# Order of the first stage: z's split, the gates and the weight splits on VectorE and GpSimd, front products, load of the last expert

## Chip, cores and metric

One Trainium2 chip, eight cores, one sequence of 256 rows on each; the weights are read by every core. The time is that of the device in microseconds, for the slowest core. A profile shows one execution, on whose slowest core the page is made.

## What is computed

Width 128, 8 experts of hidden size 512, everything in float32. `_L0_ffn_ref` is attention followed by a mixture of experts in which every expert is computed for every row.

```python
def ffn(x):
    q, k, v = x @ Wq + bq, x @ Wk + bk, x @ Wv + bv
    attn = softmax(einsum('bqh,bkh->bqk', q, k) / sqrt(128))
    x = x + einsum('bqk,bkh->bqh', attn, v) @ Wo + bo
    gates = softmax(x @ Wg + bg)
    hmid = relu(einsum('bsh,ehd->bsed', x, W1) + b1)
    eout = einsum('bsed,edh->bseh', hmid, W2) + b2
    return x + einsum('bse,bseh->bsh', gates, eout)

x = x + 0.5 * ffn(layernorm(x))
x = x + retrieval(layernorm(x))      # scores of earlier rows times powers of a decay
x = x + 0.5 * ffn(layernorm(x))
```

## The kernel before

The two runs of ffn are phases k = 0 and 1. In a phase, `attention(k)` leaves z (the row block after attention, transposed: 128 partitions by 256 columns) in `zF`, the first half by VectorE and then the second. The experts follow as 16 pairs p of hidden blocks, two pairs to an expert. Pair p has an up product (W1 by z), a relu on ScalarE, and a down product (W2 by the relu's result), which TensorE does LAG = 4 pairs later. TensorE's loop is therefore: up(p), at p = 3 the transpose of the gates (`gates_T`, L423), down(p - 4). Four banks take the up results, so up(p) needs the bank of pair p - 4.

Products are of two kinds. In phase 0 the first four pairs and the last down product are "whole": one float32 product of `wraw` (L346 up, L395 down). All others are split in three: every operand is a high part (a cast to fp32r, `whi`, `zhi`, `hhi`) and a low part (what is left, `wlo`, `zlo`, `hlo`), and TensorE adds lo by hi, hi by hi and hi by lo (L359, L360, L365 up; L407, L408, L411 down). Up from pair 4 on needs `zlo`, `whi` and `wlo` of its expert.

Who does what in phase 0:

- SP issues the loads in order: x, attention weights, experts 0 to 6 (0.5 MB each). It then waits for the transposed gates `gT`, stores them, waits for the store, loads them back broadcast to all partitions (`gbc`, two halves of 0.5 MB), and only then loads expert 7 and the shapes of the decay.
- ScalarE: both casts of expert 2 (L501, one for W1 and one for W2), then for each pair the relu (L544), behind that of pair 0 the gates' exponential (L555), behind that of pair 2 the copy of the transposed gates (L559), further casts of weights by a table (`CASTS_AT`), and from pair 7 on the cast `hhi` (L551). All in one queue, written out by hand.
- GpSimd: after small work, the low parts of the weights (L851), experts 2 to 6, two instructions each, each after ScalarE's cast. It then waits for expert 7's load, issues two casting loads of experts 0 and 1, and splits 7, 0 and 1.
- VectorE: z; two small operations of the retrieval (L800, L804); `gate_shift` (lg L691, nlmx L694, lsh L696); `split_z` (zhi L666, zlo L668); `residual` (facc L672); in pair 0 `gate_sum` (lsm, lrc) and `gate_norm` (gts L707); `hi` of pairs 4 to 6 (L679); `lo` of pairs 4 to 14 (hlo L686); from pair 8 on `gate` (L716, needs `gbc`) and `add`.

TensorE's front: 15 products of zeros (`fill`, L280), the transposes of x (L466), the product wvT by wo and that of wo and the bias (L471, L473; they need the attention weights and the parameters), the transposes of u (L288), two fills, then q and k, scores (L305) and so on.

Of the kernel before, what the change touches and what calls it, by code (L numbers as in the profile page):

```python
# [8 lines left out]
ALU = mybir.AluOpType  # L9
# [4 lines left out]
P = 128  # L14
SEQ = 256
TL = SEQ // P
NE = 8
# [11 lines left out]
NH = 6  # L29
WARM = 15  # L30

FILL = {"xT": 0, "uT": 14, "q": 2, "probs": 8, "context": 2, "up": 4, "retrieval": 2}


COL_B1 = 0
# [7 lines left out]


GATES_T_AT = (3, 4)
GATES_EVAC_AT = (2, 2)
GATE_AT = (8, 9, 10, 11, 12, 14)
GATE_HALVES = 2

# [9 lines left out]
NF = 6  # L59

W_HALF = PAIR * P
CASTS_FIRST = ((2, 0), (2, 1))
CASTS_AT = {0: ((3, 0),), 1: ((3, 1),), 2: ((4, 0), (4, 1)), 3: ((5, 0),), 4: ((5, 1),),
            5: ((6, 0),), 6: ((6, 1),), 9: ((7, 0),), 10: ((7, 1),)}
DMA_CASTS = (0, 1)
LOADS_FIRST = 7
DPOW_AT = 11


def macaron(nc, x, experts, attn_weights, params, identity, decay_shapes, out, gate_rows):  # L70
    ctx = ExitStack()
    with ctx:
# [179 lines left out]
        @block.sync  # L252
        def _(sp):
            sp.dma_start(xs[:, :, :], x).then_inc(x_in, 16)
            sp.dma_start(wattn[:, :], attn_weights).then_inc(wattn_in, 16)
            for e in range(LOADS_FIRST):
                sp.dma_start(wraw[:, e, :, :], experts[:, e, :, :]).then_inc(w_in[e], 16)
            for k in range(PHASES):

                sp.wait_ge(gT_done, k + 1)  # L260
                sp.dma_start(gate_rows[k], gT[:, :]).then_inc(gate_rows_out, 16)
                sp.wait_ge(gate_rows_out, 16 * (k + 1))
                for i in range(GATE_HALVES):
                    es = slice(i * NE // GATE_HALVES, (i + 1) * NE // GATE_HALVES)
                    sp.dma_start(gbc[:, es, :], gate_rows[k, es, :].partition_broadcast(P)).then_inc(gbc_in[i], 16)
                if k == 0:
                    for e in range(LOADS_FIRST, NE):
                        sp.dma_start(wraw[:, e, :, :], experts[:, e, :, :]).then_inc(w_in[e], 16)
                    sp.dma_start(shp[:, :, :, :], decay_shapes).then_inc(shapes_in, 16)

            sp.wait_ge(x_done, TL)
            sp.dma_start(out, xs[:, :, :]).then_inc(stored, 16)
            sp.wait_ge(stored, 16)

        @block.tensor
        def _(pe):
# [5 lines left out]
            def attention(k):  # L282

                if k:
                    fill(FILL["uT"])
                for t in range(TL):
                    pe.wait_ge((u0_done, u1_done)[t], k + 1)
                    pe.transpose(uT_ps[t], u[:, t, :], ident).then_inc(uT_ready, 1)  # L288
                fill(FILL["q"])
                pe.wait_ge(uT0_done, k + 1)  # L290
                pe.matmul(q_ps[0], wq, uT[:, tile(0)], start=True, stop=True).then_inc(q_ready, 1)
                pe.matmul(k_ps[0], wk, uT[:, tile(0)], start=True, stop=True).then_inc(k_ready, 1)
                pe.wait_ge(uT1_done, k + 1)
                pe.matmul(k_ps[1], wk, uT[:, tile(1)], start=True, stop=True).then_inc(k_ready, 1)
                pe.matmul(q_ps[1], wq, uT[:, tile(1)], start=True, stop=True).then_inc(q_ready, 1)

                for i in range(TL):
                    for kt in range(TL):
                        pe.wait_ge(k_done, TL * k + kt + 1)
                        if kt == 0:  # L300
                            pe.wait_ge(q_done, TL * k + i + 1)
                        if k == 0 and i == 1 and kt == 0:

                            pe.wait_ge(x2T_done, 1)
                        last = pe.matmul(down_ps[i][:, tile(kt)], qT[:, tile(i)], kT[:, tile(kt)], start=True, stop=True)  # L305
                    last.then_inc(sc_ready, 1)

                if k == 0:
                    pe.wait_ge(wvo_done, 1)
                for t in range(TL):  # L310
                    last = pe.matmul(up_ps[1][:, tile(t)], uT[:, tile(t)], wvo[:, :], start=True, stop=True)
                last.then_inc(vo_ready, 1)
                fill(FILL["probs"])

                for i in range(TL):
                    pe.wait_ge(attn_done, TL * k + i + 1)
                    for kt in range(TL):
                        last = pe.transpose(side[i][:, tile(kt)], ex[:, i, tile(kt)], ident)  # L318
                    last.then_inc(at_ready, 1)
                fill(FILL["context"])  # L320
                for i in range(TL):
                    pe.wait_ge(attnT_done, TL * k + i + 1)
                    if i == 0:
                        pe.wait_ge(vo_done, k + 1)
                    for kt in range(TL):
                        last = pe.matmul(context_ps[i], vo[:, kt, :], attnT[:, kt, tile(i)],  # L326
                                         start=(kt == 0), stop=(kt == TL - 1))
                    last.then_inc(a_ready, 1)
                if k:
                    fill(FILL["up"])  # L330

# [135 lines left out]
            last.then_inc(xT_ready, 1)  # L467
            fill(FILL["xT"])

            pe.wait_ge(wattn_in, 16)  # L470
            pe.matmul(up_ps[1][:, 0:P], wvT, wo, start=True, stop=True)  # L471
            pe.wait_ge(params_in, 16)
            pe.matmul(up_ps[1][:, P:P + 1], wo, pcol[:, COL_BV:COL_BV + 1], start=True, stop=True).then_inc(wvo_ready, 1)  # L473
            for k in range(PHASES):
                attention(k)

# [20 lines left out]
        def _(act):  # L497
# [67 lines left out]
            for k in range(PHASES):  # L565
                attention(k)
                if k == 0:
                    for e, n in CASTS_FIRST:
                        cast_w_hi(e, n)
                for p in range(NPAIR):  # L570
                    relu(k, p)
                    if p == 0:
                        gate_exp(k)
                    if (k, p) in HIS_ACT:
                        hi(k, p)
                    if p == GATES_EVAC_AT[k]:
                        gates_T(k)
                    if k == 0:
                        for e, n in CASTS_AT.get(p, ()):
                            cast_w_hi(e, n)  # L580
                    if k == 0 and p == DPOW_AT:
                        act.wait_ge(shapes_in, 16)
                        act.wait_ge(log_decay_done, 1)
                        act.activation(dpow[:, :, :], shp[:, 1, :, :], ACT.Exp, scale=log_decay).then_inc(dpow_done, 1)
                if k == 0:

                    for t in (1, 0):
                        act.wait_ge(centerT_ready, TL - t)
                        if t == 1:
                            act.wait_ge(qk_scale_done, 1)  # L590

                        act.activation(rqT[:, tile(t)], center_ps[t], ACT.Copy, scale=qk_scale[:, 0:1]).then_inc(rq_done, 1)
                        act.copy(rkT[:, tile(t)], center_ps[t]).then_inc(rk_done, 1)

                    for t in (1, 0):
                        act.wait_ge(center_done, 1 + TL - t)
                        act.activation(xs[:, t, :], fold_ps[t], ACT.Copy, scale=0.5).then_inc(xs_done, 1)

        @block.vector
        def _(dve):  # L600
# [69 lines left out]
            def residual():  # L670
                dve.wait_ge(x2T_done, 1)
                dve.tensor_tensor(facc[:, :], zF[:, :], x2T[:, :], ALU.add).then_inc(facc_set, 1)  # L672

            def hi(k, p):
                dve.wait_ge(relu_done, PAIR * (NPAIR * k + p + 1))
# [114 lines left out]
            for t in range(TL):  # L790
# [6 lines left out]
            dve.wait_ge(neg_logit_done, 1)  # L797
            dve.tensor_tensor(neg_abs, logit, neg_logit, ALU.min).then_inc(neg_abs_done, 1)
            attention(0)
            dve.tensor_tensor(qk_scale[:, :], pcol[:, COL_QS:COL_QS + 1], pcol[:, COL_KS:COL_KS + 1], ALU.mult  # L800
                              ).then_inc(qk_scale_done, 1)
            dve.wait_ge(log_one_done, 1)
            dve.wait_ge(low_logit_done, 1)
            dve.tensor_tensor(log_decay, low_logit, log_one, ALU.subtract).then_inc(log_decay_done, 1)  # L804
            for k in range(PHASES):
                if k:
                    normalise(2)
                    attention(1)
                gate_shift(k)
                if k == 0:  # L810
                    split_z()
                    residual()
                for p in range(NPAIR):
                    if p == 0:
                        gate_sum(k)
                    if (k, p) in HIS_DVE:
                        hi(k, p)
# [2 lines left out]
                    for e in range(NE - 2):  # L820
                        if p == GATE_AT[e]:
                            gate(k, e)
                            add(k, e)
                    if p == 0:
                        gate_norm(k)
                gate(k, NE - 2)
                add(k, NE - 2)
# [6 lines left out]
        def _(pool):  # L834
# [25 lines left out]
            pool.tensor_tensor(exp_abs, euler[:, :], neg_abs, ALU.pow).then_inc(exp_abs_done, 1)  # L860
            pool.wait_ge(ident_in, 16)
            pool.tensor_scalar(center[:, :], ident, 0.5, -0.5 / P, ALU.mult, ALU.add).then_inc(center_set, 1)
            for e in range(len(DMA_CASTS), LOADS_FIRST):
                split_w_lo(e)
            pool.wait_ge(w_in[NE - 1], 16)
            for e in DMA_CASTS:
                cast_w_hi(e)
            for e in range(LOADS_FIRST, NE):
                split_w_lo(e)
            for e in DMA_CASTS:  # L870
                split_w_lo(e)
# [51 lines left out]
```

## Time and profile before

| | us |
|---|---|
| median of 3 runs | 83.98 (83.32 to 84.17) |
| profiled execution, timed | 84.45 |
| its span, slowest core (5) | 82.7 |
| spans of all cores | 79.3 to 82.7 |

| engine, core 5 | busy us | share |
|---|---|---|
| TensorE products | 75.4 | 91% |
| VectorE | 55.2 | 67% |
| ScalarE | 52.7 | 64% |
| GpSimd | 25.5 | 31% |

The first stage's expert loop runs from about 12.3 to 42 us of core 5's span, the retrieval to 48, the second stage's attention to 55 and its expert loop to 78. In timeline rows the first number is the start, the second the duration of all of the row's instructions together; in brackets stands how long the engine was idle before and what released it.

### The profile page before, as it was taken

What the parts mean: (1) busy time and instruction counts of PE and PEld (TensorE: products, weight loads), DVE (VectorE), ACT (ScalarE), POOL (GpSimd) and SP (SyncE); (2) the same over time, 40 slices, a digit from 0 to 9 for tenths busy, and PEclk for the clock granted to TensorE, in tenths of its full rate; (3) what the DMA queues carried; (4) which work ended last, traced back from release to release, by engine and by line L of the source; (5) the groups of instructions that cost most, each with busy time, mean ns of one, the idle gap of its engine ahead of it and who ended that gap; (6) DMA issues with size and microseconds to landing.
All of it is one profiled execution on the core that took longest, in us unless ns stands there. A gap on an engine that the chain in (4) does not pass through costs nothing.

```text
span 82.7 us, 1580 instructions; the slowest of 8 cores (79.3 to 82.7 us)
## 1 busy us (share of the span) xinstructions
PE 75.4 (91%) x549; PEld 71.2 (86%) x549; DVE 55.2 (67%) x148; ACT 52.7 (64%) x131; POOL 25.5 (31%) x30
## 2 busy tenths in 40 slices
PE   4999999906999999999999969999999999999980
PEld 4998979605899999999998949899999999999950
DVE  1446734992088658797979836653858589999960
ACT  2435636964996999999306034714999999998000
POOL 1051003992999619499903120000000000000000
PEclk9999999999579999999999999999999999999999
DMA  1979999820099974910000000000003910000001
GB/s 11 269 180 198 311 319 327 317 81 8 4 61 198 394 298 83 392 48 0 0 0 0 0 0 0 0 8 0 0 4 131 319 65 0 0 0 0 4 0 63
DMA packets 2919, 8.46 MB, mean 102 GB/s; under 512 B 464, under 2 KB 864, under 8 KB 2912
## 3 DMA queue, kind: packets, MB, share of 16 engines
q1 hardware_dynamic: 2336, 7.23, 30.2%
q0 software_dynamic: 288, 1.05, 4.0%
q10 hardware_dynamic: 288, 0.09, 0.4%
q8 instruction: 4, 0.07, 0.3%
q14 instruction: 3, 0.02, 0.1%
HBM read 8.22 MB, written 0.15 MB: 101 GB/s over the span
## 4 chain that ended last, share of the span: by engine, by line
PE 79%; DVE 11%; issue 4%; POOLq 1%; POOL 1%; ACT 1%
PE up_ps L359 9%; PE up_ps L365 8%; PE up_ps L360 8%; PE down_ps L395 8%; PE down_ps L407 8%; PE down_ps L408 7%; PE down_ps L411 7%; PE up_ps L280 7%; PE down_ps L305 2%; DVE facc L672 2%; DVE zlo L668 2%; PE down_ps L318 1%; PE up_ps L346 1%; PE down_ps L326 1%; PE up_ps L326 1%
## 5 line engine op out<-in xcount | busy, mean ns | idle before, releaser
L851 POOL TENSOR_TENSOR wlo<-wraw,whi 128x512 fp32r<-128x512 f32 (+1 forms) x16 | 20.0, 1279 | 9.7 <-ACT whi L501 8.6
L544 ACT ACTIVATE hF<-up_ps,pcol 128x256 f32<-128x256 f32 x42 | 17.1, 469 | 2.8 <-PE up_ps L365 2.8
L359 PE MATMUL up_ps<-zhi,wlo 128*128 128x256 f32 x56 | 17.0, 305 | 0.0
L360 PE MATMUL up_ps<-zhi,whi 128*128 128x256 f32 x56 | 15.9, 285 | 0.0
L365 PE MATMUL up_ps<-zlo,whi 128*128 128x256 f32 x56 | 15.8, 286 | 0.0
L407 PE MATMUL down_ps<-hhi,wlo 128*128 128x256 f32 x52 | 14.7, 283 | 0.0
L408 PE MATMUL down_ps<-hhi,whi 128*128 128x256 f32 x52 | 14.6, 281 | 0.0
L411 PE MATMUL down_ps<-hlo,whi 128*128 128x256 f32 x52 | 14.6, 280 | 0.0
L280 PE MATMUL up_ps<-zeros 128*128 128x256 f32 x59 | 11.3, 336 | 1.2 <-DVE zeros L788 1.2
L686 DVE TENSOR_TENSOR hlo<-hF,hhi 128x512 fp32r<-128x512 f32 x15 | 10.3, 689 | 3.0 <-ACT hhi L551 2.6
L359 PEld LDWEIGHTS up_ps<-zhi,wlo 128*128 128x128 f32 x56 | 10.8, 193 | 0.4
L360 PEld LDWEIGHTS up_ps<-zhi,whi 128*128 128x128 f32 x56 | 10.8, 193 | 0.2
L365 PEld LDWEIGHTS up_ps<-zlo,whi 128*128 128x128 f32 x56 | 10.7, 193 | 0.0
L280 PEld LDWEIGHTS up_ps<-zeros 128*128 128x128 f32 x59 | 9.3, 230 | 1.2 <-DVE zeros L788 1.2
L407 PEld LDWEIGHTS down_ps<-hhi,wlo 128*128 128x128 f32 x52 | 9.8, 188 | 0.0
L408 PEld LDWEIGHTS down_ps<-hhi,whi 128*128 128x128 f32 x52 | 9.8, 188 | 0.0
L411 PEld LDWEIGHTS down_ps<-hlo,whi 128*128 128x128 f32 x52 | 9.8, 188 | 0.0
L686 DVE TENSOR_TENSOR hlo<-up_ps,hhi 128x512 fp32r<-128x512 f32 x11 | 7.6, 688 | 3.1 <-ACT hhi L551 2.2
L544 ACT ACTIVATE up_ps<-up_ps,pcol 128x256 f32<-128x256 f32 x22 | 8.9, 442 | 0.8 <-PE up_ps L365 0.7
L501 ACT CAST whi<-wraw 128x512 fp32r<-128x512 f32 (+1 forms) x12 | 6.9, 594 | 1.5 <-DMA wraw<-experts 1.5
L395 PE MATMUL down_ps<-hF,wraw 128*128 128x256 f32 x24 | 7.2, 432 | 0.0
L551 ACT CAST hhi<-hF 128x512 fp32r<-128x512 f32 x11 | 6.8, 622 | 0.3
(133 smaller groups left out, 117.5 us busy)
## 6 DMA issues: line engine op xcount, KB each, us to landing
wraw<-experts SPq DMA_DIRECT2D x8, 512.0 KB, 10.8
gbc<-gate_rows SPq DMA_DIRECT2D x4, 512.0 KB, 5.5
whi<-experts POOLq DMA_DIRECT2D x2, 512.0 KB, 4.6
shp<-decay_shapes SPq DMA_DIRECT2D x1, 384.0 KB, 8.5
wattn<-attn_weights SPq DMA_DIRECT2D x1, 260.0 KB, 3.0
xs<-x_rows SPq DMA_DIRECT2D x1, 128.0 KB, 2.5
out_rows<-xs SPq DMA_DIRECT2D x1, 128.0 KB, 1.7
ident_t<-identity ACTq DMA_DIRECT2D x1, 64.0 KB, 2.7
```

Source lines behind the costliest of these rows:

```text
L280: pe.matmul(up_ps[2][:, 0:SEQ], zeros[:, 0:P], zeros[:, :], start=True, stop=True)
L359: pe.matmul(dst, w1lo[:, e, tile(d)], zhi[:, :], start=True, stop=False)
L360: pe.matmul(dst, w1hi[:, e, tile(d)], zhi[:, :], start=False, stop=False)
L365: last = pe.matmul(pair_bank(k, p)[:, i * SEQ:(i + 1) * SEQ], w1hi[:, e, tile(d)], zlo[:, :], start=False, stop=True)
L395: last = pe.matmul(dst, wraw[:, e, 1, tile(d)], kept(k, p)[:, i * SEQ:(i + 1) * SEQ], start=(d == 0), stop=(d == DQ - 1))
L407: pe.matmul(dst, w2lo[:, e, tile(d)], hhi[:, slot(k, p), cols], start=(d == 0), stop=False)
L408: pe.matmul(dst, w2hi[:, e, tile(d)], hhi[:, slot(k, p), cols], start=False, stop=False)
L411: last = pe.matmul(dst, w2hi[:, e, tile(d)], hlo[:, slot(k, p), cols], start=False, stop=(d == DQ - 1))
L501: act.copy(whi[:, e, n, cols], wraw[:, e, n, cols]).then_inc((w1hi_done, w2hi_done)[n][e], 1)
L544: act.activation(h, up, ACT.Relu, bias=pcol[:, COL_B1 + n:COL_B1 + n + 1]).then_inc(relu_done, 1)
L686: dve.tensor_tensor(hlo[:, slot(k, p), :], h, hhi[:, slot(k, p), :].bitcast(F32), ALU.subtract).then_inc(lo_done, 1)
L851: pool.tensor_tensor(wlo[:, e, n, cols], wraw[:, e, n, cols], whi[:, e, n, cols].bitcast(F32), ALU.subtract).then_inc((w1lo_done, w2lo_don ...
```

## The change

In the first stage the split of z comes directly behind z on VectorE, ahead of `gate_shift`; `gate_sum` and `gate_norm` follow `gate_shift` directly, and the residual and the two small retrieval operations come behind them. GpSimd's first weight split waits for `zlo_done`. ScalarE does one cast of expert 2 ahead of relu 0 and the other behind it, before the gates' exponential; its copy of the transposed gates is behind the relu and casts of pair 3, not 2. On TensorE two fills follow the transposes of x, and the wvo products take the place of the two fills behind the transposes of u. SP issues expert 7's load with the others. Phase 1 keeps its order.

```diff
-FILL = {"xT": 0, "uT": 14, "q": 2, ...
+FILL = {"xT": 2, "uT": 14, "q": 2, ...
-GATES_EVAC_AT = (2, 2)
+GATES_EVAC_AT = (3, 2)
-CASTS_FIRST = ((2, 0), (2, 1))
+CASTS_FIRST = (2, 0)
+CAST_AHEAD_OF_GATES = (2, 1)
-LOADS_FIRST = 7
+CASTS_AHEAD_OF = 7
...
-            for e in range(LOADS_FIRST):
+            for e in range(NE):
                 sp.dma_start(wraw[:, e, :, :], experts[:, e, :, :]).then_inc(w_in[e], 16)
...
-                    for e in range(LOADS_FIRST, NE):
-                        sp.dma_start(wraw[:, e, :, :], experts[:, e, :, :]).then_inc(w_in[e], 16)
...
-                fill(FILL["q"])
+                if k == 0:
+                    pe.wait_ge(wattn_in, 16)
+                    pe.matmul(up_ps[1][:, 0:P], wvT, wo, start=True, stop=True)
+                    pe.wait_ge(params_in, 16)
+                    pe.matmul(up_ps[1][:, P:P + 1], wo, pcol[:, COL_BV:COL_BV + 1], start=True, stop=True
+                              ).then_inc(wvo_ready, 1)
+                else:
+                    fill(FILL["q"])
...
                 if k == 0:
-                    for e, n in CASTS_FIRST:
-                        cast_w_hi(e, n)
+                    cast_w_hi(*CASTS_FIRST)
                 for p in range(NPAIR):
                     relu(k, p)
+                    if k == 0 and p == 0:
+                        cast_w_hi(*CAST_AHEAD_OF_GATES)
                     if p == 0:
                         gate_exp(k)
...
             attention(0)
-            dve.tensor_tensor(qk_scale[:, :], ...
-            dve.wait_ge(log_one_done, 1)
-            dve.wait_ge(low_logit_done, 1)
-            dve.tensor_tensor(log_decay, low_logit, log_one, ALU.subtract).then_inc(log_decay_done, 1)
+            split_z()
...
                 gate_shift(k)
                 if k == 0:
-                    split_z()
+                    gate_sum(k)
+                    gate_norm(k)
                     residual()
+                    retrieval_scales()
                 for p in range(NPAIR):
-                    if p == 0:
+                    if k and p == 0:
                         gate_sum(k)
...
-                    if p == 0:
+                    if k and p == 0:
                         gate_norm(k)
...
+            pool.wait_ge(zlo_done, 1)
-            for e in range(len(DMA_CASTS), LOADS_FIRST):
+            for e in range(len(DMA_CASTS), CASTS_AHEAD_OF):
                 split_w_lo(e)
```

`retrieval_scales` is the two small operations that stood behind `attention(0)`.

## Rows read from the trace of the kernel before

**Rows 1.** All cores: span and mean granted TensorE clock.

```profile
core 0: 80.8 us, clock 1.000
core 1: 81.7 us, clock 1.000
...
core 5: 82.7 us, clock 0.979
core 6: 79.3 us, clock 1.000
```

**Rows 2.** Stretches, core 5: busy us (instructions) by engine, PEclk, DMA share, GB/s.

```profile
16.50:19.30 2.80, 0.03 (x1) 0.04 (x2) 2.64 (x5) 1.27 (x4) 2.68 (x2) 1.00 0.16 63
19.30:24.50 5.20, 5.20 (x24) 4.58 (x25) 1.43 (x3) 4.81 (x12) 3.85 (x4) 0.67 0.34 17
```

**Rows 3.** Timeline, core 5: start, duration, instruction, [idle before, releaser].

```profile
13.03 1.14 ACT L501 CAST whi<-wraw 128x512 fp32r<-128x512 f32 x2 [1.50 <-DMA wraw<-experts]
...
13.73 5.46 POOL L851 TENSOR_TENSOR wlo<-wraw,whi 128x512 fp32r<-128x512 f32 x4 [7.13 <-ACT whi L501]
13.82 0.17 DVE L691 TENSOR_TENSOR lg<-down_ps,pcol 128x16 f32<-128x16 f32 x1 [1.06 <-PE down_ps L417]
...
14.23 0.80 DVE L696 TENSOR_TENSOR lsh<-lg,nlmx 128x16 f32<-128x16 f32 x1
...
15.19 0.60 ACT L501 CAST whi<-wraw 128x512 fp32r<-128x512 f32 x1
15.27 1.38 DVE L668 TENSOR_TENSOR zlo<-zF,zhi 128x256 fp32r<-128x256 f32 x1
...
18.37 0.84 DVE L707 TENSOR_TENSOR gts<-lex,lrc 128x16 f32<-128x16 f32 x1
...
19.27 0.38 PE L423 MATMUL down_ps<-ident_t,gts 128*8 128x128 f32 x2 [2.79 <-DVE gts L707]
```

**Rows 4.** Timeline, core 6, VectorE: the split of z.

```profile
15.39 0.43 DVE L668 TENSOR_TENSOR zlo<-zF,zhi 128x256 fp32r<-128x256 f32 x1
```

**Rows 5.** Timeline, core 6: ScalarE, VectorE and TensorE, each by itself.

```profile
15.30 0.60 ACT L501 CAST whi<-wraw 128x512 fp32r<-128x512 f32 x1
...
19.81 0.60 ACT L501 CAST whi<-wraw 128x512 fp32r<-128x512 f32 x1
...
27.39 0.48 DVE L716 SCALAR_TENSOR_TENSOR down_ps<-down_ps,pcol,gbc 128x256 f32<-128x256 f32 x1
...
36.16 0.69 DVE L686 TENSOR_TENSOR hlo<-up_ps,hhi 128x512 fp32r<-128x512 f32 x1 [0.52 <-PE down_ps L411]
...
17.36 0.38 PE L423 MATMUL down_ps<-ident_t,gts 128*8 128x128 f32 x2 [1.00 <-DVE gts L707]
...
36.91 0.39 PE L411 MATMUL down_ps<-hlo,whi 128*128 128x256 f32 x1
```

**Rows 6.** Timeline, core 0: ScalarE's cast of expert 3, VectorE's last hlo of the stage.

```profile
16.66 0.60 ACT L501 CAST whi<-wraw 128x512 fp32r<-128x512 f32 x1
...
37.55 0.69 DVE L686 TENSOR_TENSOR hlo<-up_ps,hhi 128x512 fp32r<-128x512 f32 x1 [0.52 <-PE down_ps L411]
```

**Rows 7.** Waits, core 5: who waited for whom: us in total, times, longest.

```profile
DVE hhi L679 <- ACT up_ps L544: 4.1, 2, 3.8
...
ACT gT L559 <- PE down_ps L423: 1.9, 1, 1.9
```

**Rows 8.** Timeline, TensorE: two rows of core 0, then one of core 5.

```profile
5.47 0.80 PE L471 MATMUL up_ps<-wattn 128*128 128x128 f32 x2 [0.30 <-DMA wattn<-attn_weights]
...
9.05 1.77 PE L305 MATMUL down_ps<-kT,qT 128*128 128x128 f32 x8
...
7.77 1.19 PE L305 MATMUL down_ps<-kT,qT 128*128 128x128 f32 x8
```

**Rows 9.** Core 5: issue in the timeline; DMA issues of 16 to 30 us, us to landing.

```profile
21.49 0.83 SPq L265 DMA_DIRECT2D gbc<-gate_rows  x2
...
gbc<-gate_rows SPq DMA_DIRECT2D x2, 512.0 KB, 6.8
```

More of the change, by code:

```diff
@@ L30 @@
 WARM = 15
-FILL = {"xT": 0, "uT": 14, "q": 2, "probs": 8, "context": 2, "up": 4, "retrieval": 2}
+FILL = {"xT": 2, "uT": 14, "q": 2, "probs": 8, "context": 2, "up": 4, "retrieval": 2}
 COL_B1 = 0
@@ L468, in _ @@
             fill(FILL["xT"])
[L470 to L473, printed above, removed]
             for k in range(PHASES):
@@ L672, in residual, with retrieval_scales @@
                 dve.tensor_tensor(facc[:, :], zF[:, :], x2T[:, :], ALU.add).then_inc(facc_set, 1)
+            def retrieval_scales():
+                dve.tensor_tensor(qk_scale[:, :], pcol[:, COL_QS:COL_QS + 1], pcol[:, COL_KS:COL_KS + 1], ALU.mult
+                                  ).then_inc(qk_scale_done, 1)
+                dve.wait_ge(log_one_done, 1)
+                dve.wait_ge(low_logit_done, 1)
+                dve.tensor_tensor(log_decay, low_logit, log_one, ALU.subtract).then_inc(log_decay_done, 1)
             def hi(k, p):
@@ L799, in _ @@
             attention(0)
-            dve.tensor_tensor(qk_scale[:, :], pcol[:, COL_QS:COL_QS + 1], pcol[:, COL_KS:COL_KS + 1], ALU.mult
-                              ).then_inc(qk_scale_done, 1)
-            dve.wait_ge(log_one_done, 1)
-            dve.wait_ge(low_logit_done, 1)
-            dve.tensor_tensor(log_decay, low_logit, log_one, ALU.subtract).then_inc(log_decay_done, 1)
+            split_z()
             for k in range(PHASES):
@@ L867, in _ @@
                 cast_w_hi(e)
-            for e in range(LOADS_FIRST, NE):
+            for e in range(CASTS_AHEAD_OF, NE):
                 split_w_lo(e)
```

## Prediction, before the changed kernel was run

> **What bounds the kernel now.** I read the page first. The profiled execution has a span of 82.7 us; it was timed at 84.45 us, so 1.75 us lie outside the span. The median of the runs shown is 83.98, which is 0.47 less than the profiled execution. The page's chain of waits lies mostly on TensorE, so the question is where TensorE waits in the first stage.
>
> The view of all cores comes second [rows 1]. Core 5 is the slowest at 82.7 us, core 1 has 81.7 at a full granted clock, core 0 has 80.8, core 6 only 79.3. The same program on the same chip differs by 3.4 us between cores, so comparing cores is the way to find the bound.
>
> Third, the stretches of core 5 [rows 2]. From 16.5 to 19.3 us TensorE is busy for 0.03 us. From 19.3 to 24.5 us its granted clock is 0.67: part of that stretch ran at 1.2 GHz in place of 2.4. The timeline says what is late [rows 3]. TensorE's next instruction is the transpose of the gates (L423), released by VectorE's gts (L707). VectorE comes to it late: lsh takes 0.80, the split of z (L668) 1.38, gts 0.84, each beside a GpSimd split of weights that began at 13.73 (four in 5.46, so 1.37 each). On core 6 L668 took 0.43 while GpSimd stood waiting for a cast [rows 4]. All three read two SBUF tensors. The lg line next to them reads PSUM and takes 0.17 beside the same GpSimd work. So a VectorE operation with two SBUF inputs waits for the GpSimd operation that runs.
>
> Fourth, what follows. This decides the size of the gain. On core 6, ScalarE begins the cast of expert 3 at 15.30, is at the second cast after the gates at 19.81, and runs without a listed wait until the relu and cast hhi of pair 14; VectorE's hlo of that pair (the last hlo of the stage) begins at 36.16, and TensorE, which needs it (L411), resumes at 36.91 and is some hundredths late for it [rows 5]; hlo ends at 36.85. So **on a core without a stall ScalarE sets the end of the first stage, not TensorE**: 36.16 - 15.30 = 20.86 us from that cast to hlo, and 79.3 - 36.16 = 43.14 us from there to the end. Core 0 confirms the sum: its cast begins at 16.66, its hlo at 37.55, 20.89 later, and 43.25 remain to 80.8 [rows 1, 6]. On core 5 the cast begins at 15.19 [rows 3] and the sum would be 79.2; the excess of 3.5 us is ScalarE's wait for the gates transpose, 1.9 [rows 7], and 1.6 for up products that ran at the low clock and small gaps.
>
> **The change part by part.**
> *z split first.* Cast zhi and zlo go ahead of the gates' arithmetic, right after z. On core 5 z is complete at about 12.6 us. The split costs 0.28 for the cast and 0.43 [rows 4] for the subtraction, done at 13.3. Lower bound 0.43, upper 1.38 [rows 3] if GpSimd ran then; it can't, as it now waits for zlo. GpSimd's own wait costs nothing on core 5: it has to wait for ScalarE's cast anyway, whose expert-2 data only came at 13.03, so it still begins at 13.73 [rows 3]. On a core whose data come sooner it waits for the split, some tenths. Queued behind that wait are all weight splits, but the first is used only when TensorE comes to pair 4, after 16.4.
>
> *lsh.* It begins at 14.23 with GpSimd in its first split, so it still ends near 15.03 on core 5 [rows 3]. Bounds: 0.17, as lg, and 1.37, a whole split.
>
> *ScalarE's order.* The second cast of expert 2 moves behind relu of pair 0 and ahead of the gates' exponential. Between 13.03 and 15.19 ScalarE of core 5 did both casts, the relu pair and the exponential [rows 3]; in the new order it does the same four, so the exponential and then the cast of expert 3 start at about 15.1 and 15.2, as before. Nothing gained, nothing lost; the move costs up to 0.2 if the up product is late.
>
> *gates without the split and facc in between.* lsm, lrc and gts follow the exponential. With about 0.6 for the exponential and the two small operations (an estimate from the 0.17 of lg and the steps between) VectorE is at gts at about 15.8, not 18.37 [rows 3]. GpSimd's second split (from about 15.1) holds it until that ends, near 16.5; bounds 15.8 + 0.17 and 15.8 + 1.37. I take 16.5. TensorE's last whole up product ends at 16.5 [rows 2], less the gain at the front. So the 2.79 us of idle go, and with them, as I read the rows, the stretch at 0.67. Facc and the two small scale operations move behind the gates, where VectorE sat idle 3.8 us before its first cast hhi [rows 7]; they cost nothing.
>
> *ScalarE's copy of the gates, one pair later.* Before, core 5 waited 1.9 us here; now the copy stands behind two more casts and one relu, and on core 6 copy, casts and relus together took 19.81 - 15.30 = 4.5 from the cast of expert 3 [rows 5]. On core 5 it will end at 15.19 + 4.5 = 19.7. The transposed gates are then on hand since about 16.9, so the wait of 1.9 goes. With TensorE ahead and at full clock, the waits for up products go too.
>
> *Last expert loaded ahead.* SP no longer holds this load behind the gates. DMA is only 0.16 busy from 16.5 to 19.3 [rows 2], so 0.5 MB more goes there and ends before the gate rows are stored near 19.8. Before, the copy followed the transpose at 19.27 and the gate rows were issued at 21.49 [rows 3, 9]; now the copy ends about when it did, so 21.5 stands. They land in at most the 6.8 us that they took before with this load beside them [rows 9]: 28.3. VectorE asks for them at 27.39 on core 6 [rows 5], so near 27.3 on core 5. The bounds are a wait of 0 and of 1.0; I take 0 for the end, as the hlo behind the first gate frees a bank that TensorE wants only four pairs later.
>
> *Front products.* The two wvo products move behind the transposes of u, in the place of two fills, and two fills go ahead. This frees u's transposes of waiting for wattn, and I take 0.2 us off z. On core 5 that is hidden: expert 2's data at 13.03 sets the cast. Core 0 is another matter [rows 8]: TensorE idled 0.30 before wattn came at 5.47, and its eight score products took 1.77 at 9.05, against 1.19 at 7.77 on core 5. The products of the stage began 1.3 us later there, and z later still. With fills in this gap I expect few cores like it.
>
> **The sum.** Core 5: 15.19 + 20.86 + 43.14 = 79.2; with its own longer tail (43.39) 79.4. The slowest of eight will be at about 79.4, plus 1.75 outside the span: 81.15. From the profiled execution's 84.45 this is 3.3 less. I take **81.2**, with 80.6 to 81.7 for this case alone.
>
> **Rivals.**
> A, *TensorE is the bound after all.* Then all of its advance is kept. Core 6 needed 36.91 - 17.36 = 19.55 from L423 to that L411 [rows 5]; from 16.4 this is 35.95, against the 36.7 at which hlo ends by ScalarE's sum. The span is 0.8 shorter, 80.3 us in all. Against it: core 6, where the last hlo came just when TensorE wanted it, with TensorE 1 us less ahead. Chance 0.09.
>
> B, *a core whose front stays cold, as core 0.* There the cast of expert 3 starts at 16.66, GpSimd loses about 1.1 to the wait for zlo, the exponential and the cast stay where they were: 80.8 + 1.75 = 82.5. One core in eight was like this in the one execution seen. I give 0.15 that it sets the median. The Trainium skill (TensorE: Matmul & The Clock Gate, Part 4: PE-mode transpose) says that a transpose does not count as TensorE activity for its clock in the way a product does. By this the two fills taken out from behind u's transposes would be missed and the time would be that of B, 82.5; by the gap of 0.30 that the rows show, and that the two other fills now cover, it is that of the forecast.
>
> C, *the fall of the clock has another cause.* Core 5 loses 0.33 of 5.2 us, 1.7, again [rows 2], TensorE ends at 35.95 + 1.7, 0.9 past ScalarE: 82.1. Against it: cores 0 and 6 kept the clock [rows 1]. For it: so did core 1, whose span is nearly as long, so that a long idle may not be what brings the fall. Chance 0.08.
>
> D, *slower than before.* Gate rows land late. VectorE stands at the first gate, hlo of later pairs stands behind it, and ScalarE and TensorE follow. It costs from a landing at about 29.3 on, one for one; to be slower than 84.8 it has to land at 33, 11.5 us after its issue. Against it: 6.8 in the row, with more beside them than there will be. Chance 0.04.
>
> E, *no change*: the stall is held elsewhere, so that gts waits for two or three GpSimd operations (1.37 us each) and the copy of the gates waits as before: 83.5 to 84.4. Against it: each SBUF pair waited for one operation only. Chance 0.04.
>
> The forecast has 0.60. The range from 80.2 to 82.7 takes in A, B and C. A difference of 1% is about what a measurement can tell: faster by over 1% (below 83.14) 0.91, within 1% 0.05, slower 0.04.
>
> **What would show it.** TensorE idle before L423 under 0.5 us and the granted clock at 1.0 from 16 to 25; L668 at 0.43; gts ended by about 16.6; no wait of ScalarE at L559; the span of every core by its cast of expert 3 plus 64.0; no wait of VectorE for gbc. Wrong it would be if gts is as late as before, if ScalarE waits at another place, or if core 5's kind still shows 0.67.

## The result, and the profile after

The changed kernel takes 81.28 us (median of 4 runs, 81.05 to 82.85) against 83.97 before: ratio 0.9684, interval 0.9615 to 0.9752. Here and below a median is of all executions and a ratio of the undisturbed ones alone, so a median can lie above what its ratio gives. The profiled execution was timed at 81.34 us with a span of 79.6 on its slowest core, so 1.74 lie outside, as before. Forecast were 81.2 us and a slowest span of 79.4.

First, from the page before, the chain of work that ended last, by engine. Then the page after: its span and the same chain, by engine and by line. Then the view of all cores.

```profile
PE 79%; DVE 11%; issue 4%; POOLq 1%; POOL 1%; ACT 1%
```

```profile
span 79.6 us, 1581 instructions; the slowest of 8 cores (78.7 to 79.6 us)
...
PE 50%; ACT 26%; issue 7%; DVE 7%; DMA 4%; POOL 2%; POOLq 1%; DVEq 0%; ACTq 0%
ACT up_ps L546 10%; ACT whi L503 7%; PE down_ps L417 5%; PE up_ps L365 5%; PE up_ps L371 5%; PE up_ps L366 5%; PE down_ps L414 5%; PE down_ps L413 5%; DMA xs<-x_rows 4%; ACT hF L546 4%; PE up_ps L279 3%; PE down_ps L311 2%; ACT hhi L553 2%; PE down_ps L401 2%; POOL rstd L846 2%
```

```profile
core 0: 78.7 us, clock 1.000
core 1: 79.6 us, clock 0.995
...
core 6: 79.3 us, clock 0.995
```

Before, the cores lay 3.4 us apart [rows 1]; now it is 0.9. No core shows 0.979. The chain has changed hands: ScalarE had 1% of it and has 26%, nearly all of that in the first stage's relus (L546), casts of weights (L503) and casts hhi (L553). This is the bound that the prediction named.

The two stretches of [rows 2], now on core 1 (same columns):

```profile
16.50:19.30 2.80, 2.80 (x21) 2.48 (x20) 1.78 (x4) 2.80 (x7) 2.80 (x3) 1.00 0.70 275
19.30:24.50 5.20, 5.20 (x36) 4.89 (x35) 3.15 (x5) 5.20 (x14) 5.20 (x6) 1.00 0.18 50
```

TensorE goes from 0.03 us busy to 2.80, and the granted clock stays at 1.00. ScalarE and GpSimd are busy throughout. The timeline of core 1 answers to [rows 3], VectorE first, then ScalarE, GpSimd and TensorE:

```profile
13.50 0.43 DVE L671 TENSOR_TENSOR zlo<-zF,zhi 128x256 fp32r<-128x256 f32 x1
14.34 0.17 DVE L701 TENSOR_TENSOR lg<-down_ps,pcol 128x16 f32<-128x16 f32 x1 [0.41 <-PE down_ps L423]
...
14.75 0.57 DVE L706 TENSOR_TENSOR lsh<-lg,nlmx 128x16 f32<-128x16 f32 x1
...
16.00 0.71 DVE L717 TENSOR_TENSOR gts<-lex,lrc 128x16 f32<-128x16 f32 x1
...
16.97 1.24 DVE L678 TENSOR_TENSOR qk_scale<-pcol 128x1 f32<-128x1 f32 x1
```

```profile
15.47 0.60 ACT L503 CAST whi<-wraw 128x512 fp32r<-128x512 f32 x1
...
14.01 5.43 POOL L859 TENSOR_TENSOR wlo<-wraw,whi 128x512 fp32r<-128x512 f32 x4 [6.81 <-DVE zlo L671]
...
16.83 0.38 PE L429 MATMUL down_ps<-ident_t,gts 128*8 128x128 f32 x2
```

The split of z takes 0.43, not 1.38. gts ends at 16.7, when TensorE has just finished its whole products: its transpose (L429) has no idle time ahead of it. What VectorE loses beside GpSimd has moved to qk_scale: an operation on one column of 128x1 takes 1.24 us beside a GpSimd split. It lies where VectorE would wait anyway and costs nothing.

The prediction's law, that a span is the start of the cast of expert 3 (the first L503 behind the gates' exponential) plus 64.0, can be read on all eight cores. On core 1 the difference is 79.6 - 15.47 = 64.1; on the eight cores 64.0 to 64.2. Before, the same difference was 64.0 to 64.6 on the five cores where TensorE idled 1.2 us or less, and 66.8 to 67.5 on the three where it idled 2.6 or more.

### The profile page after: what moved, and what is told of

Read it like the earlier page. It is cut to its first block, busy times and chain, and to the rows that moved or that the text cites. A ratio compares the mean times of both kernels' runs of the same rounds, so it can differ in the third digit from the quotient of the medians.

```text
span 79.6 us, 1581 instructions; the slowest of 8 cores (78.7 to 79.6 us)
## 1 busy us (share of the span) xinstructions
PE 74.3 (93%) x549; PEld 69.7 (88%) x549; DVE 53.9 (68%) x148; ACT 52.3 (66%) x131; POOL 25.2 (32%) x30
## 4 chain that ended last, share of the span: by engine, by line
PE 50%; ACT 26%; issue 7%; DVE 7%; DMA 4%; POOL 2%; POOLq 1%; DVEq 0%; ACTq 0%
ACT up_ps L546 10%; ACT whi L503 7%; PE down_ps L417 5%; PE up_ps L365 5%; PE up_ps L371 5%; PE up_ps L366 5%; PE down_ps L414 5%; PE down_ps L413 5%; DMA xs<-x_rows 4%; ACT hF L546 4%; PE up_ps L279 3%; PE down_ps L311 2%; ACT hhi L553 2%; PE down_ps L401 2%; POOL rstd L846 2%
## 5 line engine op out<-in xcount | busy, mean ns | idle before, releaser
L546 ACT ACTIVATE hF<-up_ps,pcol 128x256 f32<-128x256 f32 x42 | 17.2, 472 | 3.6 <-PE up_ps L371 2.8
L546 ACT ACTIVATE up_ps<-up_ps,pcol 128x256 f32<-128x256 f32 x22 | 8.8, 438 | 0.0
L503 ACT CAST whi<-wraw 128x512 fp32r<-128x512 f32 (+1 forms) x12 | 7.1, 598 | 0.6 <-DMA wraw<-experts 0.6
L553 ACT CAST hhi<-hF 128x512 fp32r<-128x512 f32 x11 | 6.8, 621 | 0.3
L726 DVE SCALAR_TENSOR_TENSOR down_ps<-down_ps,pcol,gbc 128x256 f32<-128x256 f32 x14 | 6.8, 483 | 0.0
```

Source lines behind the costliest of these rows:

```text
L503: act.copy(whi[:, e, n, cols], wraw[:, e, n, cols]).then_inc((w1hi_done, w2hi_done)[n][e], 1)
L546: act.activation(h, up, ACT.Relu, bias=pcol[:, COL_B1 + n:COL_B1 + n + 1]).then_inc(relu_done, 1)
L553: act.copy(hhi[:, slot(k, p), :], h).then_inc(hi_act_done, 1)
```

## Experiments

Each ratio is against the kernel before on the same chip, whose median was 84.19, 84.43 and 84.56 in the three sets of runs. Below, "the sum" is the start of a core's cast of expert 3 plus 64.0. It says nothing of what happens before that cast. Spans by core are those of one profiled execution of each kernel.

**1. Is ScalarE the bound?** Two kernels load one engine each, a third relieves ScalarE. Two casts more on ScalarE:

```diff
                     if (k, p) in HIS_ACT:
                         hi(k, p)
+                    if k == 0 and p == 8:
+                        act.copy(spare[:, 0, :], wraw[:, 2, 0, :])
+                        act.copy(spare[:, 1, :], wraw[:, 2, 1, :])
```

> The changed kernel with two casts of 128x512 more on ScalarE behind pair 8 of the first stage (their results are not used). Each is 0.51 us from start to start in the rows. Theory, ScalarE sets the end of the first stage: each core's span is its cast of expert 3 plus 64.0 plus 1.0, so 79.7 to 80.6 us, and the time 82.3 (ratio to the kernel before 0.980). Rival A, TensorE sets it: ScalarE is 0.7 ahead or less, so the time moves by 0 to 0.3, ratio 0.968 to 0.972.

82.36 us, ratio 0.980 (0.971 to 0.989). The eight cores lie 1.1 to 1.2 above the sum.

Four products more on TensorE:

```diff
+                for _ in range(4 if (k, p, i) == (0, 8, 0) else 0):
+                    pe.matmul(dst, w1lo[:, e, tile(d)], zhi[:, :], start=True, stop=True)
                 pe.matmul(dst, w1lo[:, e, tile(d)], zhi[:, :], start=True, stop=False)
```

> The changed kernel with four products more on TensorE in pair 8 of the first stage, 0.12 us each, 0.47 us in all (each is written over by the product that follows, so the result is the same). Theory, ScalarE sets the end: TensorE waited 0.2 to 0.4 us for the last hlo, so these 0.47 are hidden but for 0 to 0.2; span by core = cast of expert 3 plus 64.0 to 64.2; ratio 0.968 to 0.970. Rival A, TensorE sets it: all of 0.47 shows in every core's span, plus 64.5; ratio 0.974.

81.40 us, ratio 0.968 (0.959 to 0.977); 0.0 to 0.2 above the sum. 0.47 us more on TensorE vanish, 1.0 more on ScalarE shows in full.

One cast hhi moved from ScalarE to VectorE:

```diff
-HI_ON_DVE = ((4, 5, 6), (1, 4, 7, 10))
+HI_ON_DVE = ((4, 5, 6, 7), (1, 4, 7, 10))
```

> The changed kernel with the cast hhi of pair 7 of the first stage on VectorE, not ScalarE. It takes 0.48 us from ScalarE's chain and adds 0.6 to VectorE, which has room. Theory, ScalarE sets the end: span by core is cast of expert 3 plus 63.5 to 63.7, time 80.8 to 81.0, ratio 0.962 to 0.965. Rival A, TensorE sets it: plus 64.0 as before, ratio 0.968.

80.75 us, ratio 0.956 (0.953 to 0.960), the fastest kernel of the study; all eight cores are 0.5 to 0.6 below the sum. Core 1 of this kernel:

```profile
35.42 0.69 DVE L696 TENSOR_TENSOR hlo<-up_ps,hhi 128x512 fp32r<-128x512 f32 x1 [0.52 <-ACT hhi L553]
```

Its cast of expert 3 is at 15.19, so from there to the last hlo it is 20.23 us, where it was 20.86 [rows 5]. Rival A, that TensorE sets the end, is refuted by all three.

**2. How much further does it go?** Casts hhi of pairs 7 and 13 on VectorE, and the copy of the gates at its old place.

```diff
-HI_ON_DVE = ((4, 5, 6), (1, 4, 7, 10))
+HI_ON_DVE = ((4, 5, 6, 7, 13), (1, 4, 7, 10))
-GATES_EVAC_AT = (3, 2)
+GATES_EVAC_AT = (2, 2)
```

> The changed kernel with the casts hhi of pairs 7 and 13 on VectorE and the copy of the gates behind pair 2. ScalarE's chain is 0.96 us shorter; by it alone the span is cast of expert 3 plus 63.0. TensorE needs 19.55 from the gates transpose (1.3 after that cast) to pair 14's hlo product and 42.4 to the end: plus 63.2 to 63.3. Theory: TensorE takes over and the span is plus 63.1 to 63.4, time 80.2 to 80.6, ratio 0.953 to 0.96. Rival, VectorE takes over (its hi, lo, gate and add of a pair come to 1.45 to 2.05 us against TensorE's 1.41): plus 63.6 or more, no better than pair 7 alone.

81.78 us, ratio 0.960 (0.953 to 0.967): no better than one cast moved. The cores are 0.2 to 0.4 below the sum. VectorE has taken over, as the rival said. On core 2 ScalarE's cast hhi of pair 14 (first row) ends at 34.8; VectorE comes to the hlo that needs it only at about 35.7, as its last two hlo, of pairs 13 and 14, stand in one piece behind the added cast:

```profile
34.21 0.59 ACT L553 CAST hhi<-up_ps 128x512 fp32r<-128x512 f32 x1
...
33.96 0.42 DVE L739 TENSOR_TENSOR facc<-down_ps,facc 128x256 f32<-128x256 f32 x1
34.30 0.68 DVE L689 CAST hhi<-up_ps 128x512 fp32r<-128x512 f32 x1
35.09 1.29 DVE L696 TENSOR_TENSOR hlo<-up_ps,hhi 128x512 fp32r<-128x512 f32 x2
```

**3. The place of the last load.** The changed kernel with this one edit undone:

```diff
-            for e in range(NE):
+            for e in range(NE - 1):
                 sp.dma_start(wraw[:, e, :, :], experts[:, e, :, :]).then_inc(w_in[e], 16)
...
                 if k == 0:
+                    sp.dma_start(wraw[:, NE - 1, :, :], experts[:, NE - 1, :, :]).then_inc(w_in[NE - 1], 16)
```

> The changed kernel with the last expert's load back behind the gate rows on SP. From the run with the late copy alone: the copy at 19.4 puts gate rows and then this load behind it, and ScalarE, whose cast of the last expert comes at about 28, waits for it (1.8 to 2.2 us there on three cores). Theory: a ScalarE wait of 0.5 to 2.2 us at L503 for wraw, and each core's span is cast of expert 3 plus 64.0 plus that wait; time 82.0 to 83.3, ratio 0.975 to 0.99. Rival, the place of the load is free (TensorE needs the expert only at pair 14): ratio 0.968.

83.73 us, ratio 0.9925 (0.989 to 0.997). Three quarters of the gain are gone, a little more than was expected (0.975 to 0.99). ScalarE's waits on core 0 (who waited for whom, total, times, longest):

```profile
ACT whi L504 <- DMA wraw<-experts: 2.3, 1, 2.3
```

Seven cores wait 0.5 to 2.6 us there, and six of them lie 0.1 to 0.2 more than their wait above the sum, so the load is the cause. Core 0, the seventh, is 2.7 above it. There TensorE then idles too (first view), and its granted clock falls to 0.72 (second view), 12 us after the stretch of [rows 2]. Core 5 idled 1.9 us at the same place and stayed at 1.00.

```profile
PE up_ps L366 <- DVE hlo L697: 1.8, 1, 1.8
```

```profile
28.00:32.00 4.00, 3.63 (x31) 3.43 (x30) 2.07 (x5) 1.82 (x5) 1.56 (x3) 1.00 0.58 214
32.00:36.00 4.00, 2.56 (x13) 2.59 (x14) 3.27 (x7) 3.94 (x11) 3.12 (x4) 0.72 0.78 260
```

**4. The late copy, alone and with the load.** The kernel before with

```diff
-GATES_EVAC_AT = (2, 2)
+GATES_EVAC_AT = (3, 2)
```

> The kernel before with ScalarE's copy of the transposed gates behind pair 3 in place of pair 2, nothing else. Theory: TensorE's idle before the gates transpose (1 to 2.8 us by core) stays, ScalarE's wait of 1.9 us goes. On a core like 1 the end of the stage is then set by TensorE, transpose at 18.9 plus 19.55 plus 42.4 to the end: 80.9 in place of 81.7. Cores that had no ScalarE wait keep their 79.3 to 80.8. Time 83.2 to 83.5 (ratio 0.99). Rival, the idle of TensorE alone is what costs: no core changes, ratio 1.00.

84.89 us, ratio 1.010 (1.006 to 1.014): slower, where 0.99 was expected. The copy later means gate rows later, and on SP the last load stands behind them; three cores wait for it 1.8 to 2.2 us, core 0 (span 83.1) with this row:

```profile
ACT whi L501 <- DMA wraw<-experts: 2.2, 1, 2.2
```

The slowest core, 3 with 83.4, does not wait for the load. There TensorE idled longer than on any core of the kernel before, and its clock over the span was 0.980:

```profile
20.23 0.59 PE L423 MATMUL down_ps<-ident_t,gts 128*8 128x128 f32 x2 [3.25 <-DVE gts L707]
```

With the load moved as well (in effect `LOADS_FIRST = NE`, the first eight loads in a row):

> The kernel before with the copy behind pair 3 and the last expert's load ahead of the gate rows, nothing else. With the late copy alone ScalarE waited 1.8 to 2.2 us for this load and the ratio was 1.010. Theory: that wait goes; what is left is TensorE's idle before the gates transpose, which no longer stops ScalarE. Cores with data early: plus 64.0; a core like 1: 80.9; cores whose clock falls: 82. Time 83.0 to 83.5, ratio 0.985 to 0.992. Rival, the wait for the load is not due to its place in the queue: ratio 1.005 or more.

84.89 us, ratio 1.013 (1.006 to 1.021), from three undisturbed executions. The wait for the load is gone on every core, as expected, but not the time. The slowest cores are those whose clock falls: three of eight in the profiled execution, all at 0.979, 3.4 to 3.6 above the sum. They no longer wait at the copy (0.2 us at most, on one), but each waits 2.2 us in all for up products. The five others are within 0.2 of the sum. I had expected 82 for the cores whose clock falls; they have 82.3 to 83.0, as far above the sum as in the kernel before (3.4 and 3.5). So the wait at the copy was no cost of its own there: taken away, it comes back as waits for the up products of a TensorE that is late and slow. Why this kernel is 1% slower than the one before and not equal is open. A granted clock below 0.99 was in 22 of its 40 core records and in 30 of 104 of the kernel before, run beside it, so it goes with more falls of the clock; what brings them is not shown.

The changed kernel with the copy back at pair 2:

```diff
-GATES_EVAC_AT = (3, 2)
+GATES_EVAC_AT = (2, 2)
```

> The changed kernel with ScalarE's copy of the gates back behind pair 2. Theory: the transposed gates are there at 16.2 to 16.9, ScalarE reaches the copy at 17.1 to 18.0, so it does not wait there and the span stays at cast of expert 3 plus 64.0; the gate rows land 1.5 to 2 us sooner and VectorE's wait for gbc (0.3 to 1.4 us on half of the cores) goes, which costs nothing either way. Ratio 0.966 to 0.970. Rival, the later copy brings part of the gain: ScalarE waits at L561 for 0.3 us or more, ratio 0.973.

81.43 us, ratio 0.9645 (0.960 to 0.969). Every core is within 0.2 of the sum, no wait at the copy, no VectorE wait for gate rows. The late copy brings nothing.

**5. VectorE's order alone.** In the kernel before, split of z first, `gate_sum` and `gate_norm` directly behind `gate_shift`, residual and scales last; GpSimd does not wait.

```diff
             attention(0)
+            split_z()
...
                 gate_shift(k)
                 if k == 0:
-                    split_z()
+                    gate_sum(k)
+                    gate_norm(k)
                     residual()
```

> The kernel before with VectorE's new order alone: z split first, gates in one piece, residual and the two small operations behind them. GpSimd does not wait, ScalarE's and SP's order are old. Theory: gts comes about 2 us earlier, TensorE's idle before the transpose falls below 0.5 us on cores whose expert-2 data come late (GpSimd starts at 13.4 or later); where GpSimd starts at 12.6, zlo waits for it (1.2 to 1.4 us in place of 0.43) and lsh again, so that the cast of expert 3 is at 15.3 to 16.0 as before. Spans 79.0 to 80.1, time 81.4 to 82.0 (ratio 0.97 to 0.977). Rival, GpSimd's wait is what brings the gain: zlo and gts stay at 1.4 and 0.84, TensorE idles over 1 us, ratio 0.985 or more.

83.66 us, ratio 0.992 (0.987 to 0.997), where 0.97 to 0.977 was expected. As told, no core idles before the transpose, so the rival named there (idle over 1 us) is not what happened, though its ratio is. But four cores lie 0.7 above the sum, each with 0.5 us of waiting for the last load, and two have their cast of expert 3 at 17.3 and 17.5, with spans of 82.0 and 81.6. These had z at 14.0 and 14.2 and also met the contention, on core 3:

```profile
15.26 1.38 DVE L668 TENSOR_TENSOR zlo<-zF,zhi 128x256 fp32r<-128x256 f32 x1
```

So on a late core the old order of ScalarE and GpSimd still costs: GpSimd starts at 13.8 there, ahead of z, and from the end of z to the cast it is 3.0 us, where a late core of the changed order (core 5 of the second experiment's kernel) needs 2.3. How the missing part of the gain divides between the load, the late cores and ScalarE's order is not shown: no run changes ScalarE's order alone.

**6. GpSimd's wait.** The changed kernel without `pool.wait_ge(zlo_done, 1)`:

> The changed kernel without GpSimd's wait for zlo. Theory: on cores whose first cast of expert 2 is early GpSimd starts at 12.6 and zlo takes up to 1.4 us, but it still ends before lg; lsh then finds GpSimd idle (0.17), and the cast of expert 3 is set by ScalarE's second cast of expert 2, so span and law stay: ratio 0.966 to 0.970. Rival, the wait protects the chain: cast of expert 3 0.5 to 1 us later on these cores, ratio 0.975 or more.

82.00 us, ratio 0.964 (0.960 to 0.969). All cores are within 0.2 of the sum. The wait acts before the cast of expert 3, so that stretch has to be read by itself: from the end of z to the cast it is 2.2 to 2.4 us on seven cores and 2.6 on core 6, where it was 2.3 with the wait (2.9 on core 3, which waited for its data). So the wait is not needed. With it zlo takes 0.43, without it 1.54 on core 6, where the exponential then waits 0.24 us for lsh; on two more cores the cast zhi takes 1.2 in place of 0.29, and that is hidden, since ScalarE's second cast of expert 2 now keeps GpSimd's second split away and itself sets the time of the exponential.

**7. The front.** The changed kernel with the old order on TensorE (wvo products ahead of u's transposes, fills behind):

> The changed kernel with the old front on TensorE: wvo products ahead of u's transposes, no fills there, two fills behind. Theory: z 0.2 us later on most cores, of which little is left at the cast of expert 3 (0 to 0.2); but some core has its front products at the low rate and z near 14.2 (5 of 24 cores in the three kernels with this front, 1 of 24 with the new one), and there the cast of expert 3 is near 17.0, span 81.0. Time 81.3 to 82.8, ratio 0.968 to 0.985, most likely 0.978. Rival, the front is worth its 0.2 us at most: 0.968 to 0.970.

81.55 us, ratio 0.969 (0.962 to 0.977). On cores that are not late, the second half of z starts between 11.8 and 12.9 with the old front and between 11.7 and 13.0 with the new one, so the 0.2 us I took are not seen. Two cores are late, z at 14.1 and 14.2, casts at 16.7 and 16.8, spans 80.8. Over the profiled executions of all kernels here, 10 of 48 cores are late with the old front (1 of 8 before) and 4 of 64 with the new one. But five of the six kernels with the old front differ in more than the front. In the timed executions of the one clean pair, the changed kernel and this one, one of four has such a core (80.8 or 81.0) with either front. So that the new front makes late cores rarer is not shown.

**8. The clock.** The kernel before with its idle time on TensorE filled:

```diff
             def gates_T(k):
+                if k == 0:
+                    for _ in range(22):
+                        pe.matmul(down_ps[0][:, 0:SEQ], zeros[:, 0:P], zeros[:, :], start=True, stop=True)
                 pe.wait_ge(gts_done, k + 1)
```

> The kernel before with 22 products of zeros (2.5 us) on TensorE ahead of the gates transpose, into a bank that is free there, in the place of its idle time. All waits stay. Theory: the idle time lets the clock fall; with it filled every core keeps a granted clock of 1.0 from 16 to 25 us, the slowest core is like core 1, 81.7 (2.8 over cast of expert 3 plus 64.0), none is at plus 67.4, time 83.3 to 83.6, ratio 0.99 to 0.995. On cores that idled 1.1 us only, the fills end 1.4 late: they come to plus 64.5 to 65. Rival C, the clock falls for another cause: some core still shows 0.98 and plus 67.4, ratio 1.00 or more.

84.79 us, ratio 1.001 (0.997 to 1.005). In the profiled execution all eight cores have a clock of 1.000, none is more than 3.0 above the sum. In ten executions 2 of 80 core records are below 0.99, against 30 of 104 for the kernel before, run beside it. Rival C, that the clock falls for another cause, does not hold for these falls: take the idle time away and nearly all of them go. The two that are left were not profiled. That TensorE can lose the clock at another place is shown by core 6 of the fifth experiment's kernel (0.979): it did not idle before the gates' transpose, but 1.39 us in the front for the attention weights, and its clock was 0.64 from 8 to 12 us:

```profile
6.10 0.49 PE L471 MATMUL up_ps<-wattn 128*128 128x128 f32 x2 [1.39 <-DMA wattn<-attn_weights]
...
8.00:12.00 4.00, 4.00 (x25) 4.00 (x25) 2.26 (x8) 2.00 (x8) 0.00 (x0) 0.64 1.02 313
```

The time did not improve because the fills run on every core, also where the gates would have been ready sooner: there they hold up the transpose and cost more than the clock gave. Core 4 lies 2.5 above the sum; in the kernel before, a core that idled 1.2 us or less lay 0.6 above it at most.

## Why the prediction was right, and where not

*The bound.* Right, and it made the number: ScalarE sets the end of the first stage once nothing stalls it, and 64.0 us follow its cast of expert 3. Experiment 1 shows it from three sides. The slowest span was 79.6 for 79.4, and part of that closeness is luck: the forecast took a cast at 15.19 and core 5's longer tail, 0.25 over core 6's; the slowest core had its cast at 15.47 and 64.1 behind it.

*z first, gates in one piece.* Right: zlo (L668, now L671) at 0.43, gts ended by 16.7, TensorE's idle gone on seven cores and 0.53 on core 3, granted clock 1.00. That the low clock goes with the idle time, against rival C, is shown by experiment 8. But in the 3.5 us that core 5 lost, the prediction counted 1.9 for ScalarE's wait at the copy and 1.6 for the rest. Experiment 4 shows that this is no sum of two costs: without the wait such cores still lose 3.4 to 3.6. TensorE set their end, by its idle time and its low clock together.

*GpSimd's wait costs nothing.* Right within 0.1 us; and it brings nothing that can be measured (experiment 6). The prediction took it as what keeps zlo at 0.43, which it does, but that was not needed.

*ScalarE's copy later.* I gave it the end of the wait of 1.9 us. That wait ended because the gates came sooner: with the copy at its old place the result is the same (experiment 4). This term was put to the wrong edit.

*The last load.* **This is the step that failed.** The prediction took this edit as free room on the DMA queues and gave it 0. Undone, it costs ScalarE up to 2.6 us, and the ratio goes from 0.968 to 0.9925. I asked only what it would delay (gate rows), not who waits for it: ScalarE's cast of the last expert, at about 28 us. Behind the gate rows the load is issued at 22.4 and takes 8.1 us to land (core 5 before), so it comes too late for a core whose ScalarE has not been held up. The trace before had the sign: cores 1 and 2 waited 0.6 and 0.4 us for this load, and the kernel of experiment 5, with the copy at its old place, waits 0.5. The total was right because both edits were made.

*Gate rows.* "At most 6.8 us, with less beside them" was wrong. On core 2 of the changed kernel:

```profile
gbc<-gate_rows SPq DMA_DIRECT2D x2, 512.0 KB, 7.2
whi<-experts POOLq DMA_DIRECT2D x2, 512.0 KB, 5.3
```

and GpSimd issues its two casting loads at

```profile
26.37 1.28 POOL L850 DMA_DIRECT2D whi<-experts  x2
...
30.73 0.74 POOL L842 DMA_DIRECT2D whi<-experts  x1 [2.62 <-DMA wraw<-experts]
```

(the second row is core 5 before). They used to wait for the last expert; now they run beside the gate rows. VectorE waits for these on five cores, 0.3 to 1.4 us, above the bound of 1.0. It cost little, as foreseen: cores 6 and 7 waited 1.1 and are 0.0 and 0.1 above the sum, core 3 waited 1.4 and is 0.2 above it.

*The front.* 0.2 us forecast, none seen. The gap before the attention weights (0.30 to 0.46 us on four cores) went, but one nearly as long stands in its place before u's transposes on six cores (0.25 to 0.43 us), which the prediction did not expect; core 1 of the changed kernel:

```profile
6.02 0.47 PE L287 MATMUL up_ps<-ident_t,u 128*128 128x128 f32 x1 [0.43 <-DVE u L624]
```

Rival B did occur: one of the four executions, 82.85 us with one core at 81.0, is near what B gives (82.5), but it did not set the median. The Trainium skill (TensorE: Matmul & The Clock Gate, Part 4: PE-mode transpose) says that a transpose does not count as TensorE activity for its clock in the way a product does. Whether this plays a part in the late cores these runs can't decide: both fronts have late cores, and they differ in products, fills and gaps at once.

## What to carry to other kernels

When the engine with the long idle time is relieved, ask which engine had no idle time on the cores that did not stall: it sets what the gain can be, and comparing the cores of one execution gave its length here to two tenths of a microsecond. Of a load that is moved, ask who waits for it after all other moves, not only what it delays. An engine's wait in a list is not yet a cost: here one went and the time stayed, since another engine was late by as much. Then relieve the engine that has become the bound: one cast of 0.5 us moved to VectorE gave all of 0.5, the next one nothing.

## What the runs showed of the hardware

A granted clock of 0.979 over a span was seen after idle time of TensorE at three places: 2.8 us before the gates' transpose (core 5 before), 1.8 us at about 30 us (0.978, core 0 in experiment 3) and 1.39 us in the front (core 6 in experiment 5). It does not follow each time: core 1 of the kernel before idled 2.56 us and kept 1.000, core 5 in experiment 3 idled 1.9 and kept it.

An operation of VectorE on 128x1 with two inputs in SBUF took 1.24 us beside a GpSimd split and 0.15 without (core 6 before); for zlo, 128x256, it was 1.38 and 0.43. So what is lost is about 1 us for either size. The cast zhi, which has one input, was not always free of it: beside a split it took 0.28 on core 5 before, but 1.36 on core 3 of the kernel with the late copy alone.
